# Opening transfers reordered, logits ahead of the dispatch product, fewer maximum passes on TensorE

## The edit

Three things. The first transfers: those of phi's quarter 0 move from ScalarE's DMA queue to SyncE's, behind x and ahead of the weights, and `lqk` and `phi_end` come from the host as one copy for each partition instead of being broadcast from one row by the DMA; eight fewer warm-up products precede the first transposes. The order on TensorE: from step 18 (`EARLY`) on, the logits of a step are issued ahead of the dispatch product. The maximum by TensorE: `via_pe` holds in steps 0 to 15 and in 48, 52, ... 68 only; in steps 16, 20, ... 44, 72 and 76 VectorE subtracts instead.

```diff
 def via_pe(n):
-    return n % 4 == 0 and n < 80 or n < N0
+    return n % 4 == 0 and 48 <= n < 72 or n < N0
...
             sp.dma_start(xn[:, 0:OWN, :], x[:, 0:OWN, :]).then_inc(x_in0, 16)
+            sp.dma_start(phi_raw[:, quarter(0)], phi_tb[:, quarter(0)]).then_inc(phi_in[0], 16)
+            sp.dma_start(phi_last[:, quarter(0)], phi_end[:, quarter(0)]).then_inc(phi_in[0], 16)
             sp.dma_start(w_raw[:, 0, 0:W_QK], w[0, :, 0:W_QK]).then_inc(w_in[0], 16)
-            sp.dma_start(lq, lqk.partition_broadcast(P)).then_inc(lqk_in, 16)
+            sp.dma_start(lq, lqk).then_inc(lqk_in, 16)
             for j in range(1, NQ):
...
-                sp.dma_start(phi_last[:, quarter(j)], phi_end[quarter(j)].partition_broadcast(P)).then_inc(phi_in[j], 16)
+                sp.dma_start(phi_last[:, quarter(j)], phi_end[:, quarter(j)]).then_inc(phi_in[j], 16)
...
             pe.wait_ge(s_const, 4)
-            warm_up(36)
+            warm_up(28)
             transpose_tokens(0, 0)
...
                 mix(some(MIX_BESIDE.get(n, 0)))
-                dispatch(n - LAG)
+                if n < EARLY:
+                    dispatch(n - LAG)
...
                 elif EARLY <= n < STEPS - 1:
                     logits(n + 1)
+                if n >= EARLY:
+                    dispatch(n - LAG)
                 shift(n)
...
-            act.dma_start(phi_raw[:, quarter(0)], phi_tb[:, quarter(0)]).then_inc(phi_in[0], 16)
-            act.dma_start(phi_last[:, quarter(0)], phi_end[quarter(0)].partition_broadcast(P)).then_inc(phi_in[0], 16)
             act.wait_ge(warm, 1)
...
-        "lqk": np.stack([...]),
+        "lqk": np.tile(np.stack([...]), (P, 1, 1)),
-        "phi_end": np.ascontiguousarray(a(L0_ffn_phi_w)[:, D - 1]),
+        "phi_end": np.tile(a(L0_ffn_phi_w)[:, D - 1], (P, 1)),
```

More of the change, by code:

```diff
@@ L1284, in declare @@
     out = nc.dram_tensor("out_t", (D, PT), F32, kind="ExternalOutput").ap()
-    build(nc, given("x", P, NTT, D), given("x_own_t", D, PT), given("w", NU, P, W_QK + W_V + W_O), given("lqk", 4, DH),
-          given("phi_tb", D, NS_), given("phi_end", NS_), given("expert_w", NQ, D, EB * D), given("expert_b", NE, D), out)
+    build(nc, given("x", P, NTT, D), given("x_own_t", D, PT), given("w", NU, P, W_QK + W_V + W_O), given("lqk", P, 4, DH),
+          given("phi_tb", D, NS_), given("phi_end", P, NS_), given("expert_w", NQ, D, EB * D), given("expert_b", NE, D), out)
 def kernel(L0_attn_x, L0_attn_Wq, L0_attn_Wk, L0_attn_Wv, L0_attn_Wo, L0_attn_lq1, L0_attn_lk1, L0_attn_lq2,
@@ L1305 @@
         "w": np.ascontiguousarray(w),
-        "lqk": np.stack([a(L0_attn_lq1), a(L0_attn_lk1), a(L0_attn_lq2), a(L0_attn_lk2)]),
+        "lqk": np.tile(np.stack([a(L0_attn_lq1), a(L0_attn_lk1), a(L0_attn_lq2), a(L0_attn_lk2)]), (P, 1, 1)),
         "phi_tb": np.concatenate([a(L0_ffn_phi_w).T[:D - 1], a(L0_ffn_phi_b)[None]]),
-        "phi_end": np.ascontiguousarray(a(L0_ffn_phi_w)[:, D - 1]),
+        "phi_end": np.tile(a(L0_ffn_phi_w)[:, D - 1], (P, 1)),
         "expert_w": np.ascontiguousarray(a(L0_ffn_expert_w).reshape(NQ, EB, D, D).transpose(0, 2, 1, 3).reshape(NQ, D, EB * D)),
```

## The computation

```python
xn = layernorm(x)
# branch 1: differential attention, 16 heads of 64, causal
o = softmax(q1 k1^T / 8) v1 - lam * softmax(q2 k2^T / 8) v2
attn = (0.2 * o) @ Wo
# branch 2: soft mixture of 64 experts with 32 slots each
logits = xn @ phi_w.T + phi_b            # (8, 256, 64 experts, 32 slots)
D = softmax(logits, axis=slots)          # dispatch
C = softmax(logits, axis=experts)        # combine
X_tilde = tanh(rownorm(clip(D^T xn)))    # sum over all 256 tokens and 8 groups
Y = C @ (X_tilde @ expert_w + expert_b)
out = x + attn + Y
```

## Baseline

| what | value |
|---|---|
| time, median of 3 | 395.9 us (394.56 to 397.79) |
| profiled execution, own time | 396.64 us |
| its span, slowest core | 394.8 us (cores 392.2 to 394.8) |
| busy: TensorE, VectorE | 375.1 us (95%), 320.3 us (81%) |
| busy: GpSimd, ScalarE | 293.4 us (74%), 280.5 us (71%) |
| chain of waits by engine | PE 41%, DVE 24%, ACT 12%, POOL 12%, issue 8%, DMA 2% |
| HBM read | 13.50 MB |

### Profiler output for the unedited kernel

How to read it: one execution, slowest core, us unless ns; L and a number is a source line. 1 busy time by engine, 2 the same in 40 slices (tenths; PEclk the granted TensorE clock), 3 DMA queues, 4 the chain that set the end, 5 groups by cost and what they waited for, 6 DMA issues and landing times.

```text
span 394.8 us, 6647 instructions; the slowest of 8 cores (392.2 to 394.8 us)
## 1 busy us (share of the span) xinstructions
PE 375.1 (95%) x1921; PEld 242.0 (61%) x1921; DVE 320.3 (81%) x846; ACT 280.5 (71%) x740; POOL 293.4 (74%) x299
## 2 busy tenths in 40 slices
PE   7778899989999999999999999999999999999996
PEld 3455566556666766676667666666657666576543
DVE  0569677957897999979997899989887998778951
ACT  1678769597867976597868885896949498636621
POOL 2338957899988969898899879997988676524420
PEclk9898999999999999999999999999999999999999
DMA  7990600000100010001000010002000000600000
GB/s 118 292 221 13 259 2 1 1 2 0 48 0 2 1 46 2 0 1 49 1 2 1 9 40 0 2 2 73 1 2 1 2 1 2 213 2 0 2 0 27
DMA packets 6062, 14.20 MB, mean 36 GB/s; under 512 B 510, under 2 KB 2814, under 8 KB 5388
## 3 DMA queue, kind: packets, MB, share of 16 engines
q1 hardware_dynamic: 5740, 13.27, 11.7%
q10 hardware_dynamic: 288, 0.52, 0.7%
HBM read 13.50 MB, written 0.26 MB: 35 GB/s over the span
## 4 chain that ended last, share of the span: by engine, by line
PE 41%; DVE 24%; ACT 12%; POOL 12%; issue 8%; DMA 2%; DVEq 0%; ACTq 0%
PE ps_x L540 12%; POOL disp L404 5%; DVE dsum L1077 4%; DVE e L1128 3%; PE ps_l L164 3%; DVE gmax L1063 3%; PE ps_out L669 3%; PE ps_l L166 3%; PE ps_l L165 3%; PE ps_a L556 3%; DVE disp L1070 2%; PE ps_o L599 2%; ACT e L875 2%; DMA xn<-x 2%; DVE cstat_by_quarter L1161 2%
## 5 line engine op out<-in xcount | busy, mean ns | idle before, releaser
L404 POOL TENSOR_TENSOR disp<-disp,dinv 128x512 f32<-128x512 f32 x127 | 132.0, 1063 | 38.4 <-DVE dinv L1087 38.2
L540 PE MATMUL ps_x<-disp,xn 128*128 128x512 f32 x256 | 135.2, 611 | 4.7 <-POOL disp L404 4.2
L164 PE MATMUL ps_l<-phiT,xT 128*128 128x512 f32 x122 | 92.3, 757 | 3.4 <-ACT disp L841 3.4
L1077 DVE TENSOR_REDUCE dsum<-disp 128x16 f32<-128x512 f32 x128 | 86.6, 678 | 7.8 <-ACT disp L841 7.6
L841 ACT ACTIVATE disp<-disp 128x512 f32<-128x512 f32 x96 | 60.5, 631 | 17.2 <-POOL disp L355 14.7
L875 ACT ACTIVATE e<-e,neg_max 128x256 f32<-128x256 f32 (+1 forms) x128 | 56.6, 448 | 14.2 <-DVE neg_max L1128 14.0
L355 POOL TENSOR_TENSOR disp<-disp,gmax 128x512 f32<-128x512 f32 x40 | 42.1, 1054 | 21.9 <-DVE gmax L1063 21.6
L540 PEld LDWEIGHTS ps_x<-disp,xn 128*128 128x128 f32 x256 | 41.6, 189 | 19.1 <-POOL disp L404 8.2
L166 PE MATMUL ps_l<-phiT,xT 128*128 128x512 f32 x122 | 48.5, 397 | 0.0
L165 PE MATMUL ps_l<-phiT,xT 128*128 128x512 f32 x122 | 48.4, 396 | 0.0
L1063 DVE TENSOR_REDUCE gmax<-ps_l 128x16 f32<-128x512 f32 x56 | 37.6, 672 | 12.6 <-PE ps_l L166 12.0
(11 more groups left out here) (152 smaller groups left out, 708.7 us busy)
## 6 DMA issues: line engine op xcount, KB each, us to landing
w_raw<-w SPq DMA_DIRECT2D x7, 448.0 KB, 3.3
phi_raw<-expert_w SPq DMA_DIRECT2D x2, 1024.0 KB, 5.7
phi_last<-expert_w SPq DMA_DIRECT2D x2, 1024.0 KB, 6.5
xn<-x SPq DMA_DIRECT2D x1, 1024.0 KB, 15.9
eb<-expert_b SPq DMA_DIRECT2D x4, 256.0 KB, 12.6
phi_raw<-phi_tb SPq DMA_DIRECT2D x3, 256.0 KB, 7.6
phi_last<-phi_end SPq DMA_DIRECT2D x3, 256.0 KB, 8.7
xn<-x SPq DMA_DIRECT2D x1, 768.0 KB, 12.4
```

The source lines that it names most:

```text
L164: pe.matmul(out, w_hi, m_hi, start=start, stop=False, skip_group_check=True)
L404: nc.gpsimd.tensor_tensor(part, part, dinv[:, n % R, :].unsqueeze(2).to_broadcast([P, EB, NP_]), ALU.mult).then_inc(d_norm, 1)
L540: pe.matmul(ps_x[:, 0, :], xn[:, t, :], disp[:, n % R, :], start=opens(n), stop=closes(n)).then_inc(xt_mm, 1)
L1077: nc.vector.tensor_reduce(dsum[:, n % R, :], by_expert(disp[:, n % R, :]), AX.X, ALU.add).then_inc(d_sum, 1)
```

## A guess before measuring

The prediction took the opening as bound by x's transfer and the loop by TensorE, VectorE close behind. Its sum was 395.9 - 2 - 1.5 - 0.5 = 391.9 us, likeliest 391.5 as slack hides some VectorE work; range 386.5 to 397.

## Timing with the edit

New time over old: 0.9926, so faster.

| what | before | after |
|---|---|---|
| time, median of 18 runs each | 396.67 us | 394.22 us |
| ratio, 95% interval | 1 | 0.9926 (0.9911 to 0.9941) |
| span of the profiled execution, all cores | 392.2 to 394.8 us | 389.6 to 392.4 us |
| busy TensorE / VectorE | 375.1 / 320.3 us | 371.1 / 324.2 us |

The kernel is 0.7% faster, about 2.9 us by the ratio; the two medians differ by 2.45 us. The ratio leaves out the executions of 406.9 us and more (3 of the 18 after, with a lower clock on one die, and 1 of the 18 before). The median of before is the one over all its runs beside the changed kernel; three of them stand ahead of the prediction.

A forecast was written before the change was run, and what follows sets the result against it.

The forecast's parts named there:

- its three terms: Whole kernel: first transfers and warm-up -2 us, maximum passes -1.5 us net, logits ahead of dispatch -0.5 us.
- The opening: Before the loop: x served first lands two to three us sooner, eight warm-up products go; -2 us.
- phi and the weights would return some of it: First transfers: phi and the weights queue behind each other and may return some of the gain, within the -2 us.
- The ten maximum passes: Loop: ten passes off TensorE give -2.3 us, VectorE gets ten subtractions of 0.68 us; -1.5 us net.
- the price of 0.8 us for VectorE's additions: Loop: ten subtractions, 6.8 us of VectorE time over some 90 us, return 0.8 of the 2.3 us.
- The order: Loop: logits ready 0.86 us earlier in each step shorten VectorE's and ScalarE's waits, no TensorE work removed; -0.5 us.
- the danger named beside it: Loop: TensorE waits for the logits' bank ahead of a ready dispatch product, 0.1 us in 110 steps; about 400 us.
- the order hides a part of VectorE's additions: Loop: extra slack from issuing logits first hides part of VectorE's added work; likeliest 391.5 us instead of 391.9.

## Looking back

### Why the prediction was right in its direction and where it was wrong

Forecast were 391.5 us and a range of 386.5 to 397; measured were 394.22 us. The time lies in the range. Faster by over 1% was given the highest chance, 0.50; it is 0.7%, the outcome that was given 0.38. That the sum came within 3 us is in part luck: taken alone, two of its three terms have the other sign.

**Main cause.** The gain is that of the first transfers and the shorter warm-up. With these alone the kernel took 394.07 us against 396.61 for the kernel before, ratio 0.9933, and the whole change has 0.9926. Before, own x (256 KB) landed at 4.0 to 9.1 us after its issue, depending on the core, while a second queue was being served; ahead of all others on one queue it lands at 2.8 to 3.4 us on all cores. The Trainium skill (DMA: Bandwidth & Descriptors, Queues, rings and completion order) says that each engine takes turns between its queues packet by packet; that x lands at 3 us as soon as the second queue is empty, with broadcasts behind it or without, agrees. The new transfers with the old 36 warm-up products took 394.98 us, 2.2 us below the 397.22 us of the kernel before beside them; reading `phi_end` and `lqk` by broadcast again, with 28 products, took 395.18 us with x unchanged, as the weights behind the broadcasts landed at 6.3 to 9.2 us instead of 5.2 to 8.1.

**The opening (first transfers and warm-up), forecast at -2 us: right in size, and for the reasons given.** It measured about -2.6 us. That phi and the weights would return some of it by queueing did not show: the first weights landed at 5.2 to 8.1 us after their issue instead of 6.7 to 10.6. x was to come two to three microseconds sooner; it came 0.6 to 5.7 us sooner, depending on the core. What the prediction did not see is who gains from what. Late x held only two cores before, and they set the time: the one that was slowest began step 0 at 24.8 us, now at 20.0, and ends 4.8 us sooner (390.0 us instead of 394.8). But the time is that of whichever core is slowest, and that is now another one, at 392.4 us. On the other six cores the transposes began at 11.1 to 12.5 us, with at most 0.24 us of waiting for the data behind the 36 warm-up products; now they begin at 9.5 to 10.7 us, behind the 28 products. Before, the median span of a core is 392.8 us; with the new transfers and 36 products it is 392.5, with 28 it is 390.2: for most cores the eight products are the gain, and for the slowest ones the transfers. Of the 1.5 us that the eight products put on the start of the first step only 0.9 us reached the time (0.4 by the ratios), because cores differ in where TensorE's clock falls. Core 2 after the change, the slowest, has 0.83 between 40 and 50 us:

```profile
40.00:50.00 10.00, 8.70 (x36) 5.42 (x37) 5.02 (x18) 4.27 (x12) 8.11 (x10) 0.83 0.44 141
```

Core 7, which ended 2.8 us earlier, has the low clock between 24 and 30 us, and 1.00 between 40 and 50:

```profile
24.00:30.00 6.00, 4.52 (x12) 2.89 (x13) 5.91 (x26) 5.41 (x19) 4.62 (x6) 0.72 0.58 93
...
40.00:50.00 10.00, 9.69 (x57) 6.31 (x57) 6.66 (x20) 4.98 (x12) 9.70 (x11) 1.00 0.25 78
```

The low clock lasts equally long on both. At 24 to 30 us it costs nothing that shows: steps 0 to 4 take 12.2 us on all eight cores. At 41 to 45 us it costs 1.6 us, which stay lost: steps 4 to 10 take 19.4 us on core 2 and 17.8 on the seven others. In 14 of 15 executions after the change at least one of the eight cores ended at 392.0 to 392.6 us, as core 2 does, and the median time is that of such a core.

**The ten maximum passes, forecast at -1.5 us: this is the step that failed.** The prediction took TensorE as the limit because it was busy 49.4 of 50 us, priced ten passes of 0.23 us at -2.3, and let VectorE's ten subtractions return 0.8. With the passes moved and TensorE's order left as it was, the kernel took 395.94 us, 1.9 us more than with the changed opening alone. From 90 to 155 us TensorE's waits for VectorE rose from 0.7 to 2.8 us, ScalarE now waited 2.6 us for attention maxima that VectorE makes, and steps 24 to 48 took 67.4 us instead of 66.4. So what was taken from TensorE came back as waiting for a VectorE that was busy 59.9 of 65 us before and 61.6 with the ten subtractions: the price of 0.8 us for VectorE's additions was the term that was too small. A busy share that counts the tail of each product does not show that the engine is the limit. The Trainium skill (Trainium Kernel Development and Optimization, Performance Expectations) calls matmul busy time a bad metric because matmuls are pipelined; the trace agrees, as products whose records last 0.40 us start 0.23 us apart.

**The order, forecast at -0.5 us: the gain is there, and so is the danger named beside it; which wins hangs on one step.** Issuing the logits ahead of the dispatch product gave 1.6 us in steps 80 to 126, in each run that had the order (124.7 us instead of 126.3). The prediction named as its danger that the wait for a bank would hold back a ready dispatch product, 0.1 us in each of 110 steps. (It put the result at about 400 us; 11 us on top of 391.9 are 402.9.) It came, but at one step and not in all: with the order and all passes on TensorE, the logits of step 22 waited 3.03 us for ScalarE's exponential of step 20, with a dispatch product behind them; TensorE's clock fell at the end of this wait; and the kernel took 395.72 us, 1.65 us more than without the order. Most cores lost next to nothing by it (median span 390.5 us instead of 390.2), those with the late low clock 1.7 us, and these set the time.

**Why the two together come to nothing.** On top of the changed opening the order costs 1.65 us alone, the passes 1.9 us alone, and both together 0.15 us. Added to the order, the ten passes even give 1.5 us, the size that was forecast, and that is luck: it has another reason. Once VectorE reads the bank of step 20, TensorE need not wait there for ScalarE, which is held up by the last dispatch product of quarter 3. With the order and the pass of step 20 alone moved, the kernel took 392.79 us, ratio 0.9884, 2.9 us less than with the order alone; the other nine moved passes cost 1.4 us again. They cost it in steps 10 to 24 (0.3 us), in steps 64 to 80 (0.7) and behind step 126 (0.4), and next to nothing in steps 24 to 48 (66.6 us instead of 66.5), where without the order the passes cost 1.0 us: there the prediction was right that the order hides a part of VectorE's additions. The sum of the prediction added terms that are not independent, and 1.4 of the missing 2.7 us lie there. Another 0.8 us is that before's median was 395.9 us in the three runs known then and 396.67 in eighteen.

What stays open is why steps 64 to 80 are 1.1 us longer with both edits, when the order alone costs 0.4 there and the passes alone 0.6: their sum is close to it, and it was not taken apart further. It was also not tried which of the nine other passes cost most.

### What to carry to other kernels

When several engines form a loop, a busy share near 100% does not make one of them the limit; take the work away at one step or in one stretch, see whether the steps get shorter, and if not, read for whom the relieved engine now waits. When an instruction is moved ahead of another on an engine that works in order, list the waits that it brings to the front and look for the one step at which the engine that must release it is itself held up: one such place cost 1.6 us on most cores and 3.0 on some, as much as the reordering gained in 46 steps. On eight cores price a saving on the slowest core against the next slowest, too: of 4.8 us on one core 2.4 us were left in the span of the slowest.

### What the hardware showed that was not expected

- Where TensorE's clock falls differs between the cores of one execution. After the change all eight cores have a wait of 1.8 us that ends at 25.5 to 26.5 us. On seven the clock fell to half between 0.6 us before its end and 1.2 us behind it; on core 2 it fell only at 41.5 us, just behind a wait of 1.9 us, and that core ended 2 us after most others. A wait of 1.8 us at the same place on core 4 left the clock at 1.00. With the logits issued first and all maximum passes left on TensorE it also fell at 77.0 us, in an idle time of 3.03 us, where without that order a wait of 1.56 us left it at 1.00.
- A transfer of 256 KB on one queue landed between 4.0 and 9.1 us after its issue while a second queue was filled at the same time, and at 2.8 to 3.4 us without it, all eight cores reading at once in both cases.
- Broadcasting a row of 2 KB and one of 1 KB to all partitions, instead of reading a copy for each, made the transfer behind them land at 6.3 to 9.2 us instead of 5.2 to 8.1 us after its issue, although the bytes written are the same.
